# A ViT block in one kernel: h updated in place, scalar_tensor_tensor for the division, reordered ScalarE, GpSimd and TensorE steps, and the mask matmuls of both halves ahead of the products

### Which function is being tuned?

```python
h = patches(x) @ W.T + b + positions                      # then cls_tok ahead: (64, 37, 256)
n = layernorm(h)                                          # no gain, no bias
q, k, v = [heads(n @ W_.T) * 256 ** -0.5 for W_ in (W_query, W_key, W_value)]   # 16 heads of 16
w = softmax(causal(q @ k.T * 16 ** -0.5))
h = h + (merge(w @ v) @ W_proj.T) * 256 ** -0.5
n = layernorm(h)
y = fp8(n) @ fp8(W_ffn).T * (scale_x * scale_w) + bias    # one amax over all of n, rounded to bf16
out = h + y
```

### What does the change do?

- h: VectorE writes the tokens and the sums with the attention straight into h, and statistics and layernorms read h. The three tok tiles and the copies into h go, with the waits that guarded them.
- The division of the weighted values is scalar_tensor_tensor (x 1.0 x inverse) and no longer tensor_tensor.
- The turned layernorms lie in bank[1] and no longer in bank[0], and TensorE makes them after both halves of the plain scores. The layernorm of the second group comes after the second half's exponentials on ScalarE.
- q_plain is signalled by itself; q_full follows after the attention's copy, and the rounding of q_full goes from VectorE to ScalarE. k_parity is made first and signalled by itself.
- GpSimd makes low_probs ahead of both low_queries; on VectorE low_attention comes ahead of the second statistics and the keys, and in the steps of even i the low layernorms come after both maxima and rest_of_values after the first.
- In the shifted scores the sixteen mask and maximum matmuls of both halves come ahead of all products.

```diff
@@ -112,7 +112,6 @@
...
         eps_col = sb("eps_col", [128, 1])
-        tok = [sb(f"tok{k}", [ROWS, DIM]) for k in range(3)]
         warm = sb("warm", [128, 4 * ROWS], BF16)
@@ -234,6 +232,14 @@
...
+        def h_of(g):
+            return h[0:rows_of(g), g:g + 1, :].rearrange("p g d -> p (g d)")
+        def both_halves(psum):
+            return psum[:, 0:2 * HALVES * ROWS].rearrange("p (c e t) -> p c e t", c=2, e=2)
         def runs(i, lead):
...
@@ -323,13 +329,13 @@
         def _(pe):
             def turn_layernorms(g):
-                wait(pe, attn_low_ready, g - 2)
+                wait(pe, h2_added, g - 2)
                 pe.wait_ge(ln_ready, g + 2)
...
                         at = (c * 2 + e) * 112
-                        mm = pe.transpose(bank[0][:, at:at + n], ln[e][0:n, c * 128:(c + 1) * 128], ident_sb[0:n, 0:n])
+                        mm = pe.transpose(bank[1][:, at:at + n], ln[e][0:n, c * 128:(c + 1) * 128], ident_sb[0:n, 0:n])
                 mm.then_inc(t1_done, 2)
             def turn_max(g):
@@ -376,7 +382,7 @@
...
                     else:
-                        pe.wait_ge(ln_low_ready, groups(g + 3))
+                        wait(pe, attn_low_ready, g)
                     for s in range(8):
...
@@ -408,7 +414,7 @@
...
             def queries(g):
-                wait(pe, h2_added, g - 2)
+                pe.wait_ge(ln_low_ready, groups(g + 2))
                 project(g, w_q_high, w_q_low, 1, q_done, None)
             def values(g, p):
@@ -453,6 +459,7 @@
                 for b in range(2):
                     for s in range(8):
                         at = (b * 8 + s) * ROWS
                         pe.matmul(scores[b][:, s // 4, (s % 4) * ROWS:(s % 4 + 1) * ROWS],
                                   aux_keys_wide[:, at:at + WIDE], aux_bf[:, :],
                                   start=(s % 4 == 0), stop=False, skip_group_check=True)
+                for b in range(2):
                     for half in range(HALVES):
                         for k, (ks, qs) in enumerate(products):
...
@@ -478,11 +485,9 @@
             def plain_scores(g, p):
                 n = rows_of(g)
-                pe.wait_ge(q_copied, g + 1)
-                pe.wait_ge(k_copied, g + 1)
+                pe.wait_ge(q_plain_ready, g + 1)
+                pe.wait_ge(k_parity_ready, g + 1)
                 for b in range(2):
-                    if b == 1 and p == 1 and runs(g, 1):
-                        turn_layernorms(g + 1)
                     if b == 1 and isinstance(g, int) and g == 1:
...
@@ -496,6 +501,8 @@
...
                     mm.then_inc(scores_done, 1)
+                if p == 1 and runs(g, 1):
+                    turn_layernorms(g + 1)
             def keep_busy(out_bank, count):
@@ -513,6 +520,7 @@
...
                     if tail and i < GROUPS:
+                        pe.wait_ge(k_copied, GROUPS)
                         keep_busy(bank[2], AWAIT_PROBS)
...
@@ -617,7 +625,7 @@
...
                 wait(act, t1_done, g if p == 0 else g - 1)
-                act.activation(ln[p][0:n, :], tok[p][0:n, :], ACT.Identity, bias=shift[p][0:n, 0:1],
+                act.activation(ln[p][0:n, :], h_of(g), ACT.Identity, bias=shift[p][0:n, 0:1],
                                scale=rstd[p][0:n, 0:1]).then_inc(ln_ready, 1)
             def middle_values(g, p):
@@ -629,20 +637,28 @@
...
                 wait(act, v_done, g)
-                src = bank[0][:, 0:448].rearrange("p (c e t) -> p c e t", c=2, e=2)[:, :, :, 0:ROWS]
+                src = bank[1][:, 0:448].rearrange("p (c e t) -> p c e t", c=2, e=2)[:, :, :, 0:ROWS]
                 act.activation(ln_high[:, :, :, :], src, ACT.Copy).then_inc(ln_high_ready, 2)
             def copy_queries(g):
...
                 wait(act, scores_done, 2 * g)
+                act.activation(q_plain[:, :, :, :], both_halves(bank[1]), ACT.Copy).then_inc(q_plain_ready, 2)
+            def scale_queries(g):
                 wait(act, q_low_ready, g)
-                src = bank[1][:, 0:2 * HALVES * ROWS].rearrange("p (c e t) -> p c e t", c=2, e=2)
-                act.activation(q_plain[:, :, :, :], src, ACT.Copy)
                 for e in range(2):
-                    ins = act.activation(q_full[:, :, :, e, :].rearrange("p g c t -> p c g t"), src, ACT.Copy,
+                    ins = act.activation(q_full[:, :, :, e, :].rearrange("p g c t -> p c g t"), both_halves(bank[1]), ACT.Copy,
                                          scale=parity_sb[:, e:e + 1])
                 ins.then_inc(q_copied, 2)
+            def round_queries(g, pair):
+                act.wait_ge(q_copied, groups(g + 2))
+                wait(act, shifted_done, 2 * g - 4)
+                act.activation(q_high[pair][:, :, :, :, :], q_full[:, :, :, :, :], ACT.Copy).then_inc(q_high_ready, 2)
             def round_values(g, p):
...
@@ -671,13 +687,8 @@
...
                     ins.then_inc(exp_done, 1)
-                    if b == 0 and g % 2 == 0:
-                        pair_layernorms(g + 2)
-            def pair_layernorms(g):
-                for e in range(2):
-                    if g + e < GROUPS:
-                        layernorm(g + e, e)
+                    if g % 2 == 0 and g + 2 + b < GROUPS:
+                        layernorm(g + 2 + b, b)
             def step(i, q):
...
@@ -689,14 +700,19 @@
...
                     copy_attn_t(i - 1)
+                if p == 1 and runs(i, 1):
+                    scale_queries(i + 1)
                 if runs(i, 0):
...
                 elif isinstance(i, int) and i == -2:
-                    pair_layernorms(0)
+                    layernorm(0, 0)
+                    layernorm(1, 1)
                 if runs(i, 1):
...
                     copy_layernorms(i + 2)
+                if p == 1 and runs(i, 1):
+                    round_queries(i + 1, (q + 1) % 4 // 2)
                 if runs(i, 1):
...
@@ -842,10 +858,10 @@
...
                     inverse_deviation(i - 2, SECOND, aggr2_done, eps2_added, rstd2_ready)
+                if runs(i, 0):
+                    low_probs(i)
                 if p == 1 and runs(i, 1):
                     low_queries(i + 1, (q + 1) % 4 // 2, 0)
-                if runs(i, 0):
-                    low_probs(i)
                 if p == 0 and runs(i, 4):
...
@@ -875,7 +891,7 @@
...
-            pool.wait_ge(h2_kept, GROUPS)
+            pool.wait_ge(h2_added, GROUPS)
             pass_two(round_and_add)
...
@@ -910,15 +926,13 @@
...
                 dve.wait_ge(tok_done, g + 1)
-                wait(dve, ln_ready, g - 1)
-                dve.tensor_tensor(tok[g % 2][0:n, :], bank[2][0:n, 0:DIM], row_add_sb[0:n, :], ALU.add).then_inc(h_added, 1)
+                dve.tensor_tensor(h_of(g), bank[2][0:n, 0:DIM], row_add_sb[0:n, :], ALU.add).then_inc(h_added, 1)
             def token_statistics(g):
                 n, k = rows_of(g), g % 2
-                dve.wait_ge(row_add_ready, 1)
                 dve.wait_ge(h_added, g + 1)
-                dve.bn_stats(stats[k][0:n, :], tok[k][0:n, :]).then_inc(stats_done, 1)
-                dve.tensor_copy(h[0:n, bass.ds(g, 1), :].rearrange("p g d -> p (g d)"), tok[k][0:n, :]).then_inc(h_kept, 1)
+                wait(dve, ln_ready, g - 1)
+                dve.bn_stats(stats[k][0:n, :], h_of(g)).then_inc(stats_done, 1)
                 dve.wait_ge(stats_done, g + 1)
...
@@ -927,19 +941,14 @@
...
                 wait(dve, shifted_done, 2 * g - 4)
-                src = bank[2][:, 0:2 * HALVES * ROWS].rearrange("p (c e t) -> p c e t", c=2, e=2)
+                src = both_halves(bank[2])
+                for e in range(2):
+                    ins = dve.tensor_scalar(k_parity[:, :, :, e, :].rearrange("p g c t -> p c g t"), src,
+                                            parity_sb[:, e:e + 1], None, ALU.mult)
+                ins.then_inc(k_parity_ready, 2)
                 dve.tensor_copy(k_high[pair][:, :, :, :], src).then_inc(k_high_ready, 2)
-                for e in range(2):
-                    dve.tensor_scalar(k_parity[:, :, :, e, :].rearrange("p g c t -> p c g t"), src,
-                                      parity_sb[:, e:e + 1], None, ALU.mult)
                 dve.wait_ge(k_high_ready, groups(g + 2))
                 dve.tensor_tensor(k_low[pair][:, :, :, :], src, k_high[pair][:, :, :, :].bitcast(F32), ALU.subtract).then_inc(k_copied, 2)
-            def round_queries(g, pair):
-                dve.wait_ge(q_copied, groups(g + 2))
-                wait(dve, shifted_done, 2 * g - 4)
-                dve.tensor_copy(q_high[pair][:, :, :, :, :], q_full[:, :, :, :, :]).then_inc(q_high_ready, 2)
             def rest_of_values(g, p):
...
@@ -959,29 +968,22 @@
             def add_attention(g):
...
                 dve.wait_ge(proj_done, g + 1)
-                dve.wait_ge(h_kept, g + 1)
-                wait(dve, normed_ready, g)
-                hg = h[0:n, bass.ds(g, 1), :].rearrange("p g d -> p (g d)")
```

(43 more changed lines are left out.)

### Where does the old version spend its time?

How to read it: one execution, slowest core, us unless ns; L and a number is a source line. 1 busy time by engine, 2 the same in 40 slices (tenths; PEclk the granted TensorE clock), 3 DMA queues, 4 the chain that set the end, 5 groups by cost and what they waited for, 6 DMA issues and landing times.

```text
span 341.7 us, 8125 instructions
## 1 busy us (share of the span) xinstructions
PE 294.5 (86%) x3060; PEld 238.2 (70%) x3060; DVE 263.7 (77%) x626; ACT 164.8 (48%) x276; POOL 222.2 (65%) x278
## 2 busy tenths in 40 slices
PE   6799988999999999989899899899999999535552
PEld 3677776798798789769688687787887776323331
DVE  2267599698698688697787886986986956679995
ACT  5337761644752763563655556547616633034420
POOL 8364857667858857957867777677577465225561
PEclk9699989989989899999999999999999999955555
DMA  7621030030020030020110200200000000001114
GB/s 243 210 56 37 3 81 3 0 82 2 3 82 2 0 82 3 8 76 2 42 40 2 66 16 3 82 2 3 0 4 2 2 0 2 3 0 51 55 53 124
DMA packets 7887, 13.03 MB, mean 38 GB/s; under 512 B 1309, under 2 KB 4138, under 8 KB 7850
## 3 DMA queue, kind: packets, MB, share of 16 engines
q1 hardware_dynamic: 7850, 12.53, 12.9%
HBM read 10.10 MB, written 2.42 MB: 37 GB/s over the span
## 4 chain that ended last, share of the span: by engine, by line
PE 67%; DVE 12%; issue 7%; POOL 6%; ACT 3%; DMA 3%; SPq 1%; POOLq 0%; DVEq 0%; ACTq 0%
PE bank L353 13%; PE scores L460 10%; PE scores L490 7%; PE scores L453 6%; PE bank L423 6%; PE scores L495 5%; PE bank L474 5%; PE bank L384 4%; PE bank L395 4%; POOL y_fp L865 4%; DMA row_pos_sb<-row_pos 3%; DVE row_max L955 3%; DVE weighted L995 2%; ACT probs_high L671 2%; PE bank L503 2%
## 5 line engine op out<-in xcount | busy, mean ns | idle before, releaser
L826 POOL TENSOR_TENSOR probs_low<-probs,probs_high 111x888 f16<-111x888 f32 (+1 forms) x44 | 80.5, 1841 | 7.8 <-ACT probs_high L671 7.8
L671 ACT ACTIVATE probs<-scores 111x888 f32<-111x888 f32 (+1 forms) x44 | 39.1, 889 | 16.9 <-PE scores L460 16.7
L955 DVE TENSOR_REDUCE row_max<-scores 111x8 f32<-111x888 f32 (+1 forms) x44 | 45.0, 1044 | 0.1
L811 POOL TENSOR_TENSOR q_low<-q_full,q_high 128x444 fp32r<-128x444 f32 x22 | 26.4, 1202 | 28.3 <-DVE q_high L942 28.3
L353 PE MATMUL bank<-w_tok_high,x_high 128*111 128x256 f32 (+1 forms) x126 | 37.4, 297 | 2.2 <-DVE tok L914 2.2
L671 ACT ACTIVATE probs_high<-scores 111x888 f16<-111x888 f32 (+1 forms) x44 | 39.1, 888 | 0.0
L787 POOL TENSOR_TENSOR var_eps<-mean_var,eps_col 111x1 f32<-111x1 f32 (+1 forms) x44 | 8.7, 197 | 46.8 <-DVE mean_var L976 24.5
L804 POOL TENSOR_TENSOR x_low<-x_sb,x_high 128x666 fp32r<-128x666 f32 (+1 forms) x22 | 35.8, 1628 | 1.6 <-ACT x_high L614 1.5
L353 PE MATMUL bank<-w_tok_low,x_high 128*111 128x256 f32 (+1 forms) x126 | 35.8, 285 | 0.0
L353 PE MATMUL bank<-w_tok_high,x_low 128*111 128x256 f32 (+1 forms) x126 | 35.7, 283 | 0.0
L995 DVE TENSOR_REDUCE weighted<-bank 111x68 f32<-111x204 f32 (+1 forms) x88 | 27.4, 362 | 4.3 <-PE bank L384 4.2
(11 more groups left out here) (143 smaller groups left out, 857.4 us busy)
## 6 DMA issues: line engine op xcount, KB each, us to landing
x_sb<-x_groups SPq DMA_DIRECT2D x22, 333.0 KB, 3.0
out<-h SPq DMA_DIRECT2D x10, 192.0 KB
w_tok_sb<-w_tok SPq DMA_DIRECT2D x2, 384.0 KB, 4.3
out<-h SPq DMA_DIRECT2D x10, 30.0 KB
w_q_sb<-w_q SPq DMA_DIRECT2D x1, 256.0 KB, 4.7
w_k_sb<-w_k SPq DMA_DIRECT2D x1, 256.0 KB, 8.4
w_v_sb<-w_v SPq DMA_DIRECT2D x1, 256.0 KB, 8.8
w_ffn_sb<-w_ffn SPq DMA_DIRECT2D x1, 256.0 KB, 7.2
```

The costliest lines, as they stand in the source:

```text
L671: ins = act.activation(dst[:, :, 0:n].rearrange("p (j s) t -> p j s t", j=2), scores[b][0:n, :, 0:4 * ROWS].rearrange("p j (s t) -> p j s ...
L826: pool.tensor_tensor(slots_of(probs_low, b, n), probs[0:n, part, 0:n], slots_of(probs_high, b, n), ALU.subtract).then_inc(probs_low_ready, 1)
L955: dve.tensor_reduce(row_max[0:n, b * 8:(b + 1) * 8].rearrange("p (j s) -> p j s", j=2), scores[b][0:n, :, 0:4 * ROWS].rearrange("p j (s t) ...
```

### How long did it take before?

| | |
|---|---|
| time, median of 3 (lowest to highest) | 345.2 us (344.67 to 348.42) |
| profiled execution: its time, its span | 343.51 us, 341.7 us |
| mean granted TensorE clock | 0.905 |
| busy: TensorE, VectorE, ScalarE, GpSimd | 294.5, 263.7, 164.8, 222.2 us |
| share of the chain that ended last: TensorE, VectorE, GpSimd, ScalarE | 67%, 12%, 6%, 3% |
| start of the turned attention in two steps of odd i | 170.56 and 194.84 us |
| busy in 170.5 to 194.8 us: TensorE, VectorE, ScalarE, GpSimd | 22.62, 19.82, 13.20, 17.92 us |
| the first pass ends, the second begins | at about 300 us |

### Faster or slower?

Change in run time: +8.8%.

The changed kernel takes 375.83 us (median of 4, 373.48 to 376.61), the kernel before 344.94 us beside it. The ratio is 1.088, with a 95% interval of 1.084 to 1.092: slower by 8.8%. The ratios here compare undisturbed executions alone, so one can differ a little from that of the medians beside it. The profiled execution took 376.61 us, with a span of 374.8 us and a mean granted TensorE clock of 0.797; before they were 343.51 us, 341.7 us and 0.905.

What follows compares the result with a forecast made beforehand. TensorE was taken to bound the 24.3 us pair, waiting briefly for division and exponentials. A free division gains 0.65 us a pair (339 us), a held one about nothing (345 us); likeliest 341 us, range 336 to 346.5 us.

Steps and rivals of the forecast that it cites:

- The new wait ahead of the second half of the plain scores: TensorE, step of the odd group: masks first delay the first exponentials 0.5 us, adding a wait of 0.1 to 0.3 us.
- a slack of 0.45 us: Step of the odd group: the last exponential would end 0.45 us before TensorE wants its bank; the masks use this up.
- the exponentials end 0.3 us sooner: Step of the even group: a 0.60 us layernorm leaves the space between the exponentials, ending them 0.3 us earlier despite the masks.
- The division freed from GpSimd: VectorE's division, odd group: scalar_tensor_tensor may not wait for GpSimd, about 0.9 us less per pair; somewhat less than even odds.
- The gain of the rest: Steady stage: 0.9 - 0.25 = 0.65 us gained per pair, 6 to 7 us over ten pairs, if the division is free.
- a free division: Case where VectorE's division does not wait for GpSimd: 0.65 us gained per pair, 339 us in total.
- a held one: Case where VectorE's division still waits for GpSimd: a pair gains about nothing, 345 us in total.
- The strongest way to the other side: Division still held; later exponentials and later keys cost 0.3 us a pair each, longer ScalarE chain as much: 349 us.
- later exponentials: In the slower case, ScalarE's exponentials ahead of the plain scores come later, costing 0.3 us a pair.
- later keys: Layernorm transposes after the plain scores start the even group's key projection about 0.2 us later; slower case: 0.3 us a pair.
- a longer chain through ScalarE: In the slower case, the longer chain through ScalarE adds as much as the later exponentials or keys, 0.3 us a pair.

### Why was the prediction wrong?

The main cause: the masks of both halves ahead of all products make TensorE wait for the exponentials once in every step, and these waits, up to 1.1 us long, bring TensorE's granted clock down to 1.2 GHz for about 10 us of every 27 us pair of groups. The prediction was 341 us with a range of 336 to 346.5 us; measured were 375.8 us. With this one reordering undone the kernel took 341.0 us with a ratio of 0.989; with the reordering kept and the waits filled with matmuls that compute nothing it took 343.4 us. The difference of 32 us between that run and the changed kernel is the clock, since the exponentials came no earlier (the last one ended 5.1 or 5.6 us after the first mask of the step in both) and TensorE had more to do. The plain scores around the waits use only 32 or 40 of the 128 rows of the array; whether that counts was not tried.

Point by point:

- **The clock, the step that failed.** The prediction summed durations at the upper level and had no term for the clock. The page before already showed what can happen: a mean clock of 0.905, with eights in the stage from 50 to 125 us. Stretches of 1 us from there show the clock falling to 0.50 just after TensorE's wait for the exponentials (granted clock in the third column from the end):

```profile
91.00:92.00 1.00, 0.61 (x6) 0.28 (x4) 0.04 (x1) 1.00 (x3) 0.52 (x2) 1.00 0.00 0
92.00:93.00 1.00, 1.00 (x19) 0.68 (x18) 1.00 (x2) 0.92 (x3) 1.00 (x1) 0.90 0.00 0
93.00:94.00 1.00, 1.00 (x12) 1.00 (x10) 1.00 (x3) 0.49 (x1) 1.00 (x2) 0.50 0.00 0
94.00:95.00 1.00, 1.00 (x7) 0.93 (x6) 1.00 (x2) 0.00 (x0) 1.00 (x1) 0.50 0.00 0
```

  The kernel before waited 0.39 us there, and 0.50 to 0.54 us in later pairs, where the clock held: 3 falls between 50 and 290 us. The changed one waits 1.06 us in one step and 0.57 us in the next: 17 falls. The length of the wait alone does not decide whether a fall follows: with the masks moved in the kernel before, three waits of 0.94 us passed without one and five later ones were followed by one each. What else decides was not found. The Trainium skill, page "TensorE: Matmul & The Clock Gate", section "A second HAM failure mode: psum-queue depth-cycling", describes a kernel whose TensorE idles for moments between groups of matmuls often enough that its clock goes back and forth between the two levels; this trace agrees, with 17 falls.
- **The new wait ahead of the second half of the plain scores: right in kind, too small.** The prediction said that the masks put off the first exponentials by 0.5 us and use up a slack of 0.45 us in the step of the odd group, and it counted 0.1 to 0.3 us of new waiting there. They are put off by 0.37 us. What it left out is that the shifted scores themselves take 1.99 us in place of 2.62 us in the new order, so that TensorE arrives 0.6 us sooner. In the other step it had the exponentials end 0.3 us sooner; they end 0.56 us sooner, but TensorE arrives 1.1 us sooner, since the layernorm transposes leave the gap too. Measured waits: 0.57 us and 1.06 us (before: none and 0.54 us), in total 20.7 us at the weight load where 7.7 us were.
- **What the masks cost at the upper level: nearly nothing.** A pair takes 23.55 us with the waits filled and 23.47 us with the masks put back. The two waits, filled, take 1.8 us of a pair; the shifted scores give back 1.2 us, and the wait for the division is 0.4 us shorter (0.3 us in place of 0.7 us).
- **The division freed from GpSimd: wrong.** That scalar_tensor_tensor does not wait for GpSimd got somewhat less than even odds, and the forecast of a faster kernel hung on it. In the changed kernel none of the 22 divisions lasts over 0.425 us, but only because a TensorE at half clock brings VectorE to the division after x_low, GpSimd's low part of the next patches, has ended. At the upper clock scalar_tensor_tensor was stretched to 1.58 us beside x_low (1.20 us with the waits filled), and the longest were 1.889 us against 1.908 us with tensor_tensor. The Trainium skill, page "SBUF — State Buffer", section "Who interferes with whom", says that a VectorE instruction with two inputs in SBUF contends with a GpSimd instruction that reads SBUF; the trace agrees, with both forms of the division.
- **The gain of the rest: right in size, for another reason.** The forecast was 0.65 us a pair with a free division and nothing with a held one (its own terms make that a loss of 0.25 us a pair, not nothing). Without the masks' reordering a pair takes 23.47 us where it took 24.29 us, 0.8 us less, although the division is held. The waits for the exponentials are 3.8 us (7.7 us before) and those for the division 5.6 us (7.9 us before). How much of it each of the other parts gives was not measured.
- **The strongest way to the other side** was said to be later exponentials, later keys and a longer chain through ScalarE with a held division, 349 us, a sum of delays again. Its terms, read as three times 0.3 us over ten pairs, make 9 us and so 354 us. Even that is 22 us under the measured time.
- **How the rest of the change adds to the loss.** The masks alone in the kernel before cost 3.3% (2.2 to 4.4%), but the same reordering in the changed kernel costs 375.8 us against 341.0 us, 10%. With the layernorm transposes put back into the gap, masks ahead, the kernel took 361.9 us and the clock was 0.83 to 0.85: about what the masks cost alone. So with the masks ahead about 14 of the 35 us hang on the transposes no longer standing in TensorE's gap and the layernorms' new order beside them; which of the two counts was not tried apart. With the masks put back these parts cost nothing (341.0 us).

### What carries over to other kernels?

Where TensorE's mean granted clock is under 1 outside the start and the end, look in stretches of 1 us for what stands ahead of each fall, before pricing a reordering: a change that makes such a wait longer, or that takes work out of it, can cost several times what it adds to the wait (here 1.1 us more waiting in a pair, and 3.0 us more time). An order that makes TensorE's own work shorter gains nothing where another engine ends last: the 0.6 us saved in each step came back as waiting. A wait of TensorE that can't be removed can be filled with matmuls that compute nothing, into a bank that is free; here six of them in two steps gave back 32 us. And a duration that changes after an edit is only that instruction's doing if its neighbours on the other engines still meet it.

### What did the hardware show that was not expected?

- The clock stays down much longer than the wait that stands ahead of its fall: 1.06 us of waiting, then about 7 us at the lower level with TensorE busy for 6.89 of them.
- The same wait of 0.57 us was followed by a fall eight times of nine in the changed kernel, where the clock had been low until about 5 us before it, and three times of ten with only the longer waits filled.
- The order of masks and products counts at the same clock: eight masks and twelve products, twice in turn, take 2.62 us, and sixteen masks ahead of twenty-four products 1.99 us. The products of the two halves use different rows of the array (0 to 63 and 64 to 127); whether that is why was not tried.
- Moving a GpSimd operation can stretch a VectorE operation with a single large input too: with low_probs ahead of low_queries, the second layernorm (0.41 us before) lasts until the first low_probs, about 1.9 us long, has ended. In the kernel before it had started ahead of GpSimd's operation there (198.90 and 199.06 us). That moving low_probs is what brought the two together was not tried by itself. The changed kernel:

```profile
195.72 3.76 POOL L842 TENSOR_TENSOR probs_low<-probs,probs_high 111x888 f16<-111x888 f32 x2 [0.86 <-ACT probs_high L687]
...
196.32 1.42 DVE L984 TENSOR_SCALAR normed<-h,mean_var,rstd 111x256 f32<-111x256 f32 x1
```
